# A perceiver block on one core: a front with four staging places for the first keys, the last unit's values in halves, and a reordered tail

## What was changed

Front: the context of unit 0 comes in one load of 1 MB rather than two halves. The keys of unit 0 get four staging places in place of two (the places of the low parts of keys and of queries are lent), so that all four blocks of keys are projected ahead of the query projection; the bias rows are asked for after the second block of keys is copied, not after the queries.

Last unit: each value tile of unit 7 is made in two halves of 256 columns, V in the slots of unit 6 as before and Y, the other half, in slots 114, 116, 118 and 120.

Tail: the rows of batch 1 are put into the PSUM accumulation by a product with the identity, so the residual is not added by VectorE ahead of the layer norms; transposed rows of batch 1 are copied half by ScalarE and half by VectorE; transposes and FFN of batch 0 stand behind the self projection of batch 1; that projection ends with the chunk of the local heads; two bias additions leave GpSimd; one small step of the quantisation is folded into a scaled rstd; idle places get dummy products into unused banks (`keep_clock`).

```diff
+    for t, g in enumerate((114, 116, 118, 120)):
+        plan[g] = ("Y", t, UNITS - 1)
...
-PROLOGUE = ([("T", c, 0) for c in range(C)] + [("K", m, 0) for m in range(C - 1)] + [("T", c, 1) for c in range(C)]
-            + [("K", C - 1, 0)] + [("V", t, 0) for t in range(2)])
+PROLOGUE = ([("T", c, 0) for c in range(C)] + [("K", m, 0) for m in range(C)] + [("T", c, 1) for c in range(C)]
+            + [("V", t, 0) for t in range(2)])
...
-FFN_STEPS = FIRST_QUANT + QUANT_STEPS + 1
-BIAS_STEP = 14
+FFN_STEPS = FIRST_QUANT + QUANT_STEPS
+BIAS_STEP = 8
...
-SELF = (113, 114)
...
-FFN_AT = {0: 115, 1: 116, 2: 116, 3: 116, 4: 117}
-FFN_AT.update({n: 113 + n for n in range(5, 15)})
+SELF = (113, 115)
...
+FFN_AT = {0: 117, 1: 118, 2: 118, 3: 118, 4: 119}
+FFN_AT.update({n: 115 + n for n in range(5, 11)})
...
+KEEP_CLOCK = range(123, ALL_SLOTS)
...
-        bank_of.update({("T", c, 1): (score[0], score[1], proj[1], score[3])[c] for c in range(C)})
+        bank_of.update({("T", c, 1): (score[2], score[3], proj[0], proj[1])[c] for c in range(C)})
...
-        lqk_bank = (att[0], score[2])
...
+        late_bank = score[2]
+        lqk_bank = (att[0], score[0])
...
-        lvgv_bank = (att[0], proj[0])
+        lv_bank = (att[0], att[1])
+        gv_bank = (att[0], proj[0])
...
+        def value_cols(kind, u):
+            if u < UNITS - 1:
+                return slice(0, E)
+            return slice(0, E // 2) if kind == "V" else slice(E // 2, E)
...
+        def k_stage(m, u):
+
+            if u == 0:
+                return (k_hi[:, 0], k_hi[:, 1], k_lo[:], q1_lo[:].rearrange("p c q -> p (c q)"))[m]
+            return k_hi[:, K_NUM["K", m, u] % 2]
...
-            for n, (first, count) in enumerate(((0, P), (P, E - P))):
-                cols = slice(2 * P * n, 2 * P * (n + 1))
-                sp.dma_start(raw[:, :, cols], context(0)[:, :, cols]).then_inc(first_loaded[n], 16)
-                if n:
-                    sp.dma_start(xt[:], x.rearrange("b p e -> p b e")).then_inc(x_loaded, 16)
-                cols = slice(first, first + count)
-                sp.dma_start(wkv_raw[:, :, cols], weight(xWkv)[:, :, cols]).then_inc(wkv_loaded[n], 16)
+            sp.dma_start(raw[:], context(0)).then_inc(first_loaded, 16)
+            sp.dma_start(wkv_raw[:, :, 0:2 * P], weight(xWkv)[:, :, 0:2 * P]).then_inc(wkv_loaded[0], 16)
+            sp.dma_start(xt[:], x.rearrange("b p e -> p b e")).then_inc(x_loaded, 16)
...
             move_keys(1, 0)
+            for n, row in enumerate((xbkv[E:2 * E], xbo, fb)):
+                sp.dma_start(bias_rows[:, n], row.partition_broadcast(P)).then_inc(rows_loaded, 16)
             move_keys(2, 0)
+            move_keys(3, 0)
...
-            for n, row in enumerate((xbkv[E:2 * E], xbo, fb)):
-                sp.dma_start(bias_rows[:, n], row.partition_broadcast(P)).then_inc(rows_loaded, 16)
             reload_raw(2)
-            move_keys(3, 0)
...
             def ffn_power(b):
-                pool.wait_ge(rows_step[b], 4)
+                pool.wait_ge(rows_step[b], 4 - b)
                 power(b)
+                pool.wait_ge(done["rstd_tail"], 2 * b + 2)
+                nc.gpsimd.tensor_scalar(rstd_scaled[:, b:b + 1], rstd[:, b:b + 1], 1.0 / FP6_MAX, None, ALU.mult
+                                        ).then_inc(done["rstd_scaled"], 1)
...
             norm_power(1)
-            norm_bias(1)
             ffn_power(1)
-            ffn_bias(1)
...
-                if n >= 2:
-                    _, m2, u2 = K_ORDER[n - 2]
+                if n >= C:
+                    _, m2, u2 = K_ORDER[n - C if n < C + 2 else n - 2]
...
-            for c in range(2):
-                split_T(c, 0)
+            split_T(0, 0)
             split_weight(0)
-            for c in range(2, C):
+            for c in range(1, C):
                 split_T(c, 0)
             split_weight(1)
+            split_weight(2)
             act.wait_ge(cols_ready, 2)
             split_K(0, 0)
-            for n in range(2, C):
-                split_weight(n)
-            split_K(1, 0)
+            split_weight(3)
+            for m in range(1, C):
+                split_K(m, 0)
...
-            split_K(2, 0)
...
-                nc.scalar.activation(qs[:, :, m], score[2 + m // 2][:, (m % 2) * 256:(m % 2) * 256 + 256]
+                nc.scalar.activation(qs[:, :, m], score[m // 2][:, (m % 2) * 256:(m % 2) * 256 + 256]
...
-            split_K(C - 1, 0)
...
-                nc.scalar.activation(flat3(normT[:, b]), normT_bank[b][:], ACT.Copy).then_inc(done["norm_T_out"], 1)
+                chunks = C if b == 0 else C // 2
+                nc.scalar.activation(flat3(normT[:, b, 0:chunks]), normT_bank[b][:, 0:chunks * TQ], ACT.Copy
+                                     ).then_inc(done["norm_T_out"], 1)
...
-                act.wait_ge(done["lvgv_done"], b + 1)
+            def gv_out(b):
+                act.wait_ge(done["gv_done"], b + 1)
                 act.wait_ge(done["attn_zero"], 2 * b + 1)
...
+                    ins = nc.scalar.activation(gv[b][HALF:P, GG * half:GG * (half + 1), 0:HALF],
+                                               gv_bank[b][rows, P:P + GW // 2].rearrange("p (g n) -> p g n", g=GG), ACT.Copy)
+                ins.then_inc(done["gv_out"], 1)
+
+            def lv_out(b):
+                act.wait_ge(done["lv_done"], b + 1)
+                nc.scalar.activation(lv[:, b], lv_bank[b][:, 0:P], ACT.Copy).then_inc(done["lv_out"], 1)
...
             lqk_out(1)
             gk_exp(1)
             gq_exp(1)
+            gv_out(1)
             dots_exp(1)
-            lvgv_out(1)
-            quant_T_out(0)
+            lv_out(1)
             gq_T_out(1)
+            glob_out(1)
             dots_T_out(1)
             loc_out(1)
-            glob_out(1)
+            quant_T_out(0)
             quant_T_out(1)
...
+                bank, par, cols = bank_of[kind, t, u], u % 2, value_cols(kind, u)
+                w = slice(E + cols.start, E + cols.stop)
                 for c in range(C):
...
+                    nc.tensor.matmul(bank[:, cols], ctxT_hi[:, par, c, k], wkv_hi[:, c, w], start=c == 0, stop=False)
+                    nc.tensor.matmul(bank[:, cols], ctxT_hi[:, par, c, k], wkv_lo[:, c, w], start=False, stop=False)
+                    ins = nc.tensor.matmul(bank[:, cols], ctxT_lo[:, par, c, k], wkv_hi[:, c, w],
                                            start=False, stop=c == C - 1)
...
-            for c in range(2):
+            for c in range(C):
                 transposed(c, 0)
             pe.wait_ge(cols_loaded, 32)
             nc.tensor.transpose(score[0][:, 0:P], bias_stage, ident[:]).then_inc(cols_T, 1)
-            keep_clock(6, score[1], ident[:])
-            for c in range(2, C):
-                transposed(c, 0)
-            keep_clock(8, score[1], ident[:])
+            keep_clock(4, score[1], ident[:])
...
-            first_keys(0)
-            first_keys(1)
+            for m in range(C):
+                first_keys(m)
...
-            first_keys(2)
-            pe.wait_ge(xT_out, B)
...
+            pe.wait_ge(xT_out, B)
...
-                if m == 2:
-                    pe.wait_ge(drained, NUM["T", C - 1, 1] + 1)
...
-                    ins = nc.tensor.matmul(score[2 + m // 2][:, (m % 2) * 256:(m % 2) * 256 + 256],
+                    ins = nc.tensor.matmul(score[m // 2][:, (m % 2) * 256:(m % 2) * 256 + 256],
...
-            first_keys(C - 1)
...
                 else:
                     pe.wait_ge(drained, len(ORDER))
+                    if groups.start == 0:
+                        pe.wait_ge(done["bias_added"], B)
+                        nc.tensor.matmul(cross_bank[b][:], ident[:], xt[:, b], start=True, stop=False)
                     pe.wait_ge(done["rows_1"], groups.stop)
                 for m in groups:
-                    ins = nc.tensor.matmul(cross_bank[b][:], outT[:, b, m], wo_sb[b][:, m], start=m == 0, stop=m == C - 1)
+                    ins = nc.tensor.matmul(cross_bank[b][:], outT[:, b, m], wo_sb[b][:, m],
+                                           start=m == 0 and b == 0, stop=m == C - 1)
...
+            def transposed_rows(b, bank, ready, half_ready):
                 for c in range(C):
-                    ins = nc.tensor.transpose(normT_bank[b][:, c * P:(c + 1) * P], xn[:, b, c * P:(c + 1) * P], ident[:])
-                ins.then_inc(done["norm_T"], 1)
+                    to = late_bank if b and c >= C // 2 else bank
+                    ins = nc.tensor.transpose(to[:, c * P:(c + 1) * P], xn[:, b, c * P:(c + 1) * P], ident[:])
+                    if b and c == C // 2 - 1:
+                        ins.then_inc(ready, 1)
+                ins.then_inc(half_ready if b else ready, 1)
...
                     for c in range(C):
+                        if b and n == 0 and c == C // 2:
+                            pe.wait_ge(done["norm_T_late"], 1)
...
                 for c in range(C):
```

(169 more changed lines are left out.)

82 lines of the change are left out of this document (38 added, 44 removed).

## The program it belongs to

```python
x = x + xattn(layernorm(x), ctx)      # 16 heads of 32, 128 queries, 2048 keys, batch 2
x = x + attn(layernorm(x))            # 4 local causal heads, 12 global heads of causal linear attention
x = x + ffn(layernorm(x))             # both operands rounded to an fp6 grid in blocks of 32

# xattn: q = x@Wq+bq; k, v = ctx@Wkv+bkv; scores = q k^T / sqrt(32)
#        attn = softmax(scores, axis=2)      # over the QUERIES, for each key and head
#        out = attn @ v, then @ Wo + bo
# attn:  q, k, v = x@Wq, x@Wk, x@Wv
#        local heads:  softmax(causal(q k^T)) v in a window of 128
#        global heads: softmax(q) times (elu(k)+1)^T v of the first 64 rows, for rows 64 and on
#        both @ Wo + bo
# ffn:   quantise x and weight to the grid, x @ weight^T + bias
```

## The kernel as it stood

| | before |
|---|---|
| median of 3 runs | 384.52 us (382.71 to 384.67) |
| time of the profiled execution | 385.86 us |
| its span in the profile | 384.0 us |
| mean granted TensorE clock | 0.969 |
| busy TensorE / weight load | 357.1 us (93%) / 285.7 us (74%) |
| busy VectorE / ScalarE / GpSimd | 236.8 us (62%) / 252.1 us (66%) / 56.1 us (15%) |

### Profiler output for the unedited kernel

How to read it: one execution, slowest core, us unless ns; L and a number is a source line. 1 busy time by engine, 2 the same in 40 slices (tenths; PEclk the granted TensorE clock), 3 DMA queues, 4 the chain that set the end, 5 groups by cost and what they waited for, 6 DMA issues and landing times.

```text
span 384.0 us, 7591 instructions
## 1 busy us (share of the span) xinstructions
PE 357.1 (93%) x2685; PEld 285.7 (74%) x2685; DVE 236.8 (62%) x435; ACT 252.1 (66%) x1160; POOL 56.1 (15%) x61
## 2 busy tenths in 40 slices
PE   8979699999999999999999999989999997659885
PEld 8767488888888888888887887778888865435463
DVE  3855355887787688678653853574755557764193
ACT  3544158888788788778874886786797779605200
POOL 7100112111111111111111311100111111220020
PEclk9998989999999999999999999999999998858999
DMA  7951860364447454553646563753533334700001
GB/s 235 385 132 25 226 176 0 91 185 119 111 111 200 109 125 102 182 183 90 194 102 186 180 194 80 211 171 82 178 85 96 84 85 123 289 1 0 2 0 55
DMA packets 28838, 49.79 MB, mean 130 GB/s; under 512 B 4728, under 2 KB 9088, under 8 KB 27904
## 3 DMA queue, kind: packets, MB, share of 16 engines
q1 hardware_dynamic: 28784, 49.30, 45.5%
q10 hardware_dynamic: 16, 0.00, 0.0%
HBM read 23.60 MB, written 0.52 MB: 63 GB/s over the span
## 4 chain that ended last, share of the span: by engine, by line
PE 78%; DVE 8%; ACT 4%; issue 4%; DMA 3%; SPq 2%; POOL 1%; POOLq 0%; ACTq 0%
PE score L788 12%; PE att L795 7%; PE proj L710 7%; PE proj L711 7%; PE proj L712 7%; PE proj L701 7%; PE proj L703 7%; PE proj L702 7%; PE proj L692 3%; PE score L725 2%; ACT ex L634 2%; DMA bias_rows<-in_L_ffn_bias 2%; DMA kS<-k_hi 2%; PE score L761 1%; DVE negmax L1269 1%
## 5 line engine op out<-in xcount | busy, mean ns | idle before, releaser
L634 ACT ACTIVATE ex<-score,negmax 128x128 f32<-128x128 f32 x512 | 180.6, 376 | 52.1 <-DVE negmax L1269 51.4
L1269 DVE TENSOR_REDUCE negmax<-score 128x4 f32<-128x512 f32 x128 | 87.4, 685 | 65.0 <-PE score L788 64.8
L634 ACT ACTIVATION_READ_ACCUMULATOR ex<-score,negmax 128x1 f32 x512 | 110.0, 215 | 0.0
L443 POOL TENSOR_TENSOR vn<-v,rsums 128x512 f32<-128x512 f32 x31 | 36.0, 1160 | 234.1 <-DVE rsums L1280 234.1
L710 PE MATMUL proj<-wkv_hi,ctxT_hi 128*128 128x512 f32 x128 | 51.1, 399 | 3.5 <-DVE v L1095 2.7
L701 PE MATMUL proj<-ctxT_hi,wkv_hi 128*128 128x512 f32 x128 | 51.1, 399 | 1.0 <-DVE ctxT_lo L1074 1.0
L711 PE MATMUL proj<-wkv_lo,ctxT_hi 128*128 128x512 f32 x128 | 50.9, 398 | 0.0
L712 PE MATMUL proj<-wkv_hi,ctxT_lo 128*128 128x512 f32 x128 | 50.8, 397 | 0.0
L703 PE MATMUL proj<-ctxT_hi,wkv_lo 128*128 128x512 f32 x128 | 50.6, 395 | 0.0
L702 PE MATMUL proj<-ctxT_lo,wkv_hi 128*128 128x512 f32 x128 | 50.5, 395 | 0.0
L1095 DVE TENSOR_TENSOR v<-proj,bias_rows 128x512 f32<-128x512 f32 x32 | 22.0, 691 | 28.5 <-PE proj L712 23.0
(11 more groups left out here) (235 smaller groups left out, 441.0 us busy)
## 6 DMA issues: line engine op xcount, KB each, us to landing
kS<-k_hi SPq DMA_DIRECT2D x128, 64.0 KB, 2.0
kS<-k_hi SPq DMA_DIRECT2D x64, 128.0 KB, 2.4
raw<-in_ctx SPq DMA_DIRECT2D x7, 1024.0 KB, 5.5
kS<-k_lo SPq DMA_DIRECT2D x56, 128.0 KB, 2.3
raw<-in_ctx SPq DMA_DIRECT2D x2, 512.0 KB, 5.0
v<-in_L_xattn_Wq SPq DMA_DIRECT2D x1, 1024.0 KB, 10.8
ex<-in_L_xattn_Wkv SPq DMA_DIRECT2D x1, 1024.0 KB, 11.2
fw<-in_L_ffn_weight SPq DMA_DIRECT2D x1, 1024.0 KB, 9.2
```

The costliest lines, as they stand in the source:

```text
L443: nc.gpsimd.tensor_tensor(vn[:, q % 2].rearrange("p t (j d) -> p t j d", j=HG), v[:, u % 2, :, m * P:(m + 1) * P].rearrange("p t (j d) -> ...
L634: ins = nc.scalar.activation(ex[:, q % 2, t, j], score[t][:, j * TQ:(j + 1) * TQ], ACT.Exp, bias=negmax[:, t, j:j + 1], accum_out=sums[:, ...
L1269: nc.vector.tensor_reduce(negmax[:, t], score[t][:].rearrange("p (j q) -> p j q", j=HG), AX.X, ALU.max, negate=True).then_inc(maxed, 1)
```

## Timing with the edit

Run time went down by 3.9%.

| | before | changed |
|---|---|---|
| median | 384.32 us (382.71 to 384.67, 4 runs) | 368.24 us (367.73 to 369.04, 4 runs) |
| ratio, 95% interval | | 0.9613 (0.9562 to 0.9664) |
| the profiled execution, its span | 385.86 us, 384.0 us | 367.73 us, 365.9 us |
| granted TensorE clock | 0.969 | 1.00 |

The kernel is 16.1 us faster by the medians. The ratio on record has its own interval; the two medians alone give 0.958, which lies inside it. Medians and ranges in this document are of all executions, while ratios leave out slow ones, which lie more than 1.5% above the fastest of their kernel.

What follows compares the result with a forecast made beforehand. The prediction took three stages to be bound by waits rather than work. Its terms, 9 + 3 + 2.5 + 0.7 + 3.5 + 2 = 20.7 us, gave 363.8 us; allowing for new waits it said 364.5 us, range 358.5 to 371.5.

Steps and rivals of the forecast that it cites:

- the front: Start of the kernel: four staging places and earlier bias rows gain 9 us, idle and half-clock together.
- the halved values: Last unit: half of unit 7's values, 48 products or some 5.5 us, move into its slots; 3 us gained.
- the self attention: Batch 1: six products (2.81 us) behind the global heads and batch 0's FFN products leave the path; 3.5 us gained.
- the dummies: Tail: dummies hold up the clock, halving about 7 us of products; 2.5 us gained after their cost.
- one step too large: Front: with four staging places the query projection should end near 29 us instead of 34.6 us.
- The tail up to the local projections: Tail: 2.5 us from dummies holding the clock, and 0.7 us for the residual VectorE no longer adds.
- six products of its self projection: Self attention of batch 1: the six products behind the global heads, 2.81 us, leave the path.
- the other half of the term: Self attention of batch 1: the FFN products of batch 0 in between leave the path, within the 3.5 us.
- The FFN of batch 1: End of the tail: residual (0.69 us), GpSimd's collision with the 1.64 us step, and half a copy go; 2 us gained.

## Looking back

### Why the prediction was right in direction and 3.7 us too low

The forecast was 364.5 us (358.5 to 371.5); the kernel took 368.24 us where the kernel before takes 384.32 us. The main cause is the front: it ends 10.6 us sooner at the first quarter (four slots), and 9.8 us of that are still there at the end of the sixth of the eight units, of 18.1 us between the two profiled spans. The tail behind the last slots brings most of the rest. The direction and the largest term came out; of the terms, the halved values and the self attention were too large, and the front and the dummies are right in size in part by luck.

**The front, forecast 9 us, measured 9.8 us.** The reading was that the third block of keys waits for a staging place and thereby holds up the query projection, that late bias rows then stop the third value tile, and that an idle TensorE comes back at half clock. The late rows and the half clock showed in runs of their own, as follows. In the changed kernel the third value tile starts at 38.01 us in place of 47.03 us, and the first quarter ends 10.6 us sooner, the pace after the wait making up the other 1.6 us. With the bias rows asked for late again the changed kernel took 376.20 us, with a wait of 5.37 us on TensorE and a granted clock of 0.62 in the 5 us behind it. With the early rows as the only change to the kernel before, the first quarter ended 5.3 us sooner and the kernel took 380.61 us beside 383.11 us, so half of that lead did not show in the medians. The rest of the new front without the early rows ended the first quarter 2.8 us sooner, so 2.5 us exist only with both: each hides behind the other's wait. What the staging places are worth by themselves is not shown. The forecast was that with them the query projection ends near 29 us; it ended at 31.5 us in place of 34.6 us. Of this lead of 3.1 us, 2.5 us were there at the first product of the first keys (8.65 us in place of 11.17 us), before a place was needed, and the forecast had no term for that; the fourth block of keys now stands ahead of the query projection, and its 12 products (2.8 us) take up most of what the places free. So the 9 us came out near the measured ones with one step too large and one source left out. Between quarter 0 and quarter 23 the lead shrinks from 10.6 to 9.8 us, a few hundredths in each quarter; what does this was not looked into.

**The halved values, forecast 3 us, measured 1.25 us.** This is a term that was mis-sized. Moving 48 products (5.5 us at 0.115 us each) out of a unit where TensorE is the limit did bring 4.2 us by the end of the seventh unit (unit 6, quarters 24 to 27). The last unit (unit 7, quarters 28 to 31) then gave most of it back, as it had little idle time to offer: with whole values TensorE was idle for 1.9 us in its first three quarters (28 to 30), and in the kernel before for 2.4 us (quarter 29 busy 5.61 of 7.46 us, quarter 30 5.04 of 5.59 us). With whole values the changed kernel took 369.37 us, 1.1 us more, on another occasion; the 1.25 us are read from the two traces at the end of quarter 30. The other changes in these slots cost 0.5 us, so units 6 and 7 together show 0.7 us. The forecast read 7.62 busy of 10 us in the last unit, which leaves 2.4 us idle, and still priced the move at 3 us, more than the hole holds. That the place of the pieces was to blame was my next theory, and it fell: with the late halves two to four slots later the kernel took 368.02 us, with quarters 28 and 29 shorter and quarter 30 2.3 us longer.

**The tail up to the local projections, forecast 3.2 us, measured 3.4 us, for other reasons.** The forecast was that dummies hold the clock and are worth 2.5 us net, and that step failed; the size of the term came out by luck. They do hold it: with them the granted clock is 1.00, without them it is 0.50 from 327 to 333 us, and the stretch from the transposes to the dots takes 5.62 us with and 8.03 us without. But they stand ahead of real products among the last products with the values: the last scaled values are ready at 323.25 us and their products start at 325.82 us. The transposes start 3.1 us later, 2.8 us after a difference that is there before the first dummy, so in these traces the dummies bring nothing and cost about 0.4 us. Without them the kernel took 367.03 us, 1.2 us less by the medians but the same against the kernel before measured beside it (0.9615 and 0.9613), so how much faster it is without them is open. The 3.4 us do not come from them. Without dummies the last values and the last output projection already run at full clock (the pair in 1.10 us, before in 2.04 us); from the last scaled values to the end of that projection it is 2.1 us (322.67 to 324.76), before 4.1 us (334.51 to 338.63). That TensorE comes to them from fuller slots is the likely reason (it is idle for 1.85 us in quarter 29 of the kernel before and for none in the same quarter without the dummies), and no run tests it. The residual addition of 0.69 us ahead of the layer norm is gone, and from the start of the transposes to the first local product, at half clock in both, it is 1.16 us (327.45 to 328.61) in place of 1.80 us (341.83 to 343.63), with the copy shared by two engines.

**The self attention of batch 1, forecast 3.5 us, measured 2.0 us.** The step that failed is that six products of its self projection, 2.81 us, would leave the path. They left the place behind the global heads and went to the place ahead of the local heads, where the copy of the transposed weights (of the local heads' softmax) is there at 344.46 us and TensorE is taken until 346.6 us. With the six products left out the kernel took 366.13 us, 2.1 us less, and the FFN's layer norm began at 346.76 us in place of 348.68 us. A product is off the path only if it runs while TensorE would wait; these wait for the global heads' output at 343.74 us, when the local heads' input is only 0.7 us away. The 2.0 us that did come go with the other half of the term: transposes and FFN products of batch 0, which took TensorE for 0.66, 1.12 and 1.02 us in this stretch before, now stand behind the self projection. No run tests that half by itself.

**The FFN of batch 1, forecast 2 us, measured 2.1 us.** From its first VectorE step to the end of the span it takes 17.2 us in place of 19.3 us: the addition of the residual (0.69 us) is gone, the step that took 1.64 us beside a GpSimd addition takes 0.69 us (0.95 us less), one small step is folded away (0.2 us), and transposes and copy are shared by two engines (0.4 us). Against this, the layer norm's subtraction takes 0.75 us from PSUM in place of 0.51 us. The Trainium skill, in "GPSIMD Engine Reference", section "Key points", says that GpSimd shares its SBUF interfaces with VectorE and contends with VectorE instructions that have two SBUF inputs. By that rule the slow step, which has two such inputs, should shrink once GpSimd's addition leaves, and the trace agrees: 1.64 us before and 0.69 us after. The step ahead of it, also with two SBUF inputs, took 0.69 us although GpSimd's addition is recorded from 0.04 us after its start (the profile's spans of GpSimd are rough); no run takes out this addition alone.

The forecast of 20.7 us in all and the 18.1 us of the spans differ by the last two units with the values (2.3 us), the self attention (1.5 us), and 1.1 us the other way in the other terms. The medians are 16.1 us apart and not 18.1, because the profiled execution of the kernel before was 1.5 us above its median and that of the changed kernel 0.5 us below.

### What to carry to other kernels

Work moved from a full stretch to a slack one is worth at most the idle time that the slack stretch has on that engine, not the size of the work: take length less busy, quarter by quarter. A product leaves the path only if its inputs come while the engine would wait; when it is moved, look for what stands behind it in the new place. Dummies that hold the clock belong where TensorE waits anyway; ahead of products that are ready they cost their full length, which the pace they save behind them has to earn back (here 2.8 us against 2.4 us). When several changes share a front, look for the first mark that both traces have: a lead that is there ahead of the change one credits belongs to something else.

### What the runs showed of the hardware

- A gap of 2.7 us was followed by half clock. Without the dummies TensorE was busy for 1.52 of the 3 us from 322 to 325 us and idle from 324.8 us to 327.45 us; the granted clock was 0.85 in 325 to 327 us, 0.50 in 327 to 333 us, and 0.96 in 333 to 336 us, with TensorE busy nearly without a break from 327.45 us (2.51 of the 3 us from 327 us, all of the next 6 us).
- In this kernel two halves cost TensorE what one whole costs: the products of 128x256 start every 0.115 us or so at full clock (305.46, 305.57, 305.69 us), those of 128x512 every 0.23 us.
- The layer norm's scaling of 128x512 took 0.81 us with its input in PSUM, where it took 0.55 us with the input in SBUF before; so skipping the residual addition (0.69 us) saved 0.43 us there. The Trainium skill, in "VectorE: DVE Perf Modes", section "Why PSUM operands drop a tier", says that an fp32 operand in PSUM keeps such an operation at its basic rate, and the two durations agree with that.
- The kernels with the old tail spread more than those with the new one: the kernel before took 379.91 to 390.07 us in 24 executions, and with the early bias rows 378.07 to 384.09 us in 10; the changed kernel took 367.73 to 369.04 us in 4, and the one without the dummies 366.85 to 367.59 us in 4. The profiled execution of the kernel before shows half clock in the last unit and the tail, and its fastest execution of all had a mean granted clock of 0.986, its slowest 0.956. That the clock makes the spread is likely, and not shown.
